# A transformer block with conditioning: the attention branch's gate moved from VectorE to ScalarE and GpSimd in six of eight superblocks

## What was changed

For the branches of superblocks 0 to 5, ScalarE reads ps_b, adds the bias and writes zT; GpSimd multiplies zT by the gate in place. The branches of superblocks 6 and 7 stay with VectorE. On TensorE the branch transposes move behind the queries for t = 2 to 6.

```diff
+        GATE_POOL = NS - 2
...
+            def gate_branch(t):
+                z = per_batch(zT[:, :])
+                if t == 0:
+                    pool.wait_ge(ada_ready, 2)
+                pool.wait_ge(z_raw, t + 1)
+                pool.tensor_tensor(z, z, ada(GATE1, t), ALU.mult).then_inc(z_ready, 1)
...
                 if t > 0:
                     rstd_units(t + 3)
                     normalize(t + 3)
+                if 0 < t <= GATE_POOL:
+                    gate_branch(t - 1)
...
                 prob_transposes(n - 1, 1)
-                if t > 1:
+                if t == NS - 1:
                     branch_transposes(t - 2)
...
                 if t + 1 < NS:
                     project_q(t + 1)
+                    if t > 1:
+                        branch_transposes(t - 2)
...
+            def take_branch(t):
+                act.wait_ge(wo_ps, t + 1)
+                if t:
+                    act.wait_ge(zT_ps, t)
+                else:
+                    act.wait_ge(obias_ready, 1)
+                nc.scalar.activation(zT[:, :], ps_b[:, :], ACT.Identity, bias=obias[:, :]).then_inc(z_raw, 1)
...
                 exps(n + 1)
                 if t + 2 < NS:
                     mask_k(t + 2)
+                if t <= GATE_POOL:
+                    take_branch(t - 1)
                 if t == 4:
                     act.wait_ge(w1_in, 16)
...
-                gate1(t - 1)
+                if t > GATE_POOL:
+                    gate1(t - 1)
                 normalize_heads(n)
```

More of the change, by code:

```diff
@@ L135, in dit_block @@
             "attn_ready"))
-        (attnT_ps, attnT_ready, wo_ps, z_ready, zT_ps, x2_ready) = map(sem, (
-            "attnT_ps", "attnT_ready", "wo_ps", "z_ready", "zT_ps", "x2_ready"))
+        (attnT_ps, attnT_ready, wo_ps, z_raw, z_ready, zT_ps, x2_ready) = map(sem, (
+            "attnT_ps", "attnT_ready", "wo_ps", "z_raw", "z_ready", "zT_ps", "x2_ready"))
         (ff_ps, hid_hi_ready, hid_ready, w2_ps, z2_ready, z2T_ps, y_ready, y_out) = map(sem, (
```

## The program it belongs to

```python
ada = (c @ W_ada + b_ada)[:, None, :]
shift1, scale1, gate1, shift2, scale2, gate2 = jnp.split(ada, 6, axis=-1)
h = _layernorm(x) * (1.0 + scale1) + shift1
Q, K, V = h @ Wq + bq, h @ Wk + bk, h @ Wv + bv      # 16 heads of 8
attn = softmax(Q K^T / sqrt(8), over the 32 keys)
attn_out = (attn @ V) @ Wo + bo
x = x + gate1 * attn_out
h = _layernorm(x) * (1.0 + scale2) + shift2
return x + gate2 * (gelu(h @ W1 + b1) @ W2 + b2)
```

## Baseline

| | before |
|---|---|
| time, median of 3 runs (lowest, highest) | 159.41 us (157.31, 753.84) |
| profiled execution: its own time | 157.37 us |
| profiled execution: span of the trace | 155.6 us |
| TensorE matmuls busy | 142.5 us (92%) |
| VectorE busy | 135.2 us (87%) |
| ScalarE busy | 116.5 us (75%) |
| GpSimd busy | 109.0 us (70%) |
| TensorE clock granted | 0.9 or more of full speed in all 40 slices |

### One profiled run, no edit

The page is one execution under the profiler, slowest core; times in us unless marked ns, Lnnn a source line. Parts: engine busy times, 40 slices in busy tenths (PEclk is TensorE's granted clock), DMA queues, the critical chain, the costliest instruction groups (busy, mean ns, idle before and its releaser), DMA issues.

```text
span 155.6 us, 5420 instructions
## 1 busy us (share of the span) xinstructions
PE 142.5 (92%) x2135; PEld 105.4 (68%) x2135; DVE 135.2 (87%) x303; ACT 116.5 (75%) x191; POOL 109.0 (70%) x117
## 2 busy tenths in 40 slices
PE   5977779978999999989999899999989999999992
PEld 4843356755777767777686777676868677888861
DVE  4997997897799899989999999967999999966863
ACT  1889836866877878878888468998697967798950
POOL 8789997546584785837977879965489999837000
PEclk9999999999999999999999999999999999999999
DMA  4960263074544564455445300000012020201213
GB/s 133 283 177 2 60 155 80 0 159 125 99 112 92 91 152 84 82 152 92 86 95 84 86 6 0 0 4 0 9 60 72 0 67 0 67 16 55 67 49 88
DMA packets 13543, 11.83 MB, mean 76 GB/s; under 512 B 1855, under 2 KB 11342, under 8 KB 13518
## 3 DMA queue, kind: packets, MB, share of 16 engines
q1 hardware_dynamic: 12158, 10.24, 28.5%
q10 hardware_dynamic: 1360, 1.25, 2.7%
HBM read 3.35 MB, written 2.10 MB: 35 GB/s over the span
## 4 chain that ended last, share of the span: by engine, by line
PE 64%; DVE 12%; issue 6%; ACT 5%; POOL 4%; ACTq 3%; DMA 2%; SPq 1%; DVEq 0%; POOLq 0%
PE ps_s L475 9%; PE ps_o L503 6%; DVE hid_lo L1003 6%; PE ps_p L489 6%; PE ps_b L521 4%; PE ps_x L489 3%; ACTq L191 3%; PE ps_q L430 2%; PE ps_q L433 2%; PE ps_q L431 2%; PE ps_p L548 2%; PE ps_b L527 2%; PE ps_b L516 2%; PE ps_k L423 2%; PE ps_k L430 2%
## 5 line engine op out<-in xcount | busy, mean ns | idle before, releaser
L1003 DVE TENSOR_TENSOR hid_lo<-hid,hid_hi 128x512 fp32r<-128x512 f32 x32 | 27.6, 871 | 4.0 <-ACT hid L818 3.8
L337 POOL TENSOR_TENSOR h_lo<-hT,h_hi 128x512 fp32r<-128x512 f32 x14 | 18.8, 1344 | 11.8 <-ACT h_hi L807 11.8
L954 DVE TENSOR_REDUCE smax<-ps_s 128x32 f32<-128x1024 f32 x16 | 19.6, 1223 | 3.5 <-PE ps_s L475 3.2
L333 POOL TENSOR_TENSOR hT<-hT,adaT 128x512 f32<-128x512 f32 x15 | 17.2, 1146 | 5.4 <-DVE hT L938 4.9
L961 DVE TENSOR_TENSOR sdif<-ps_s,smax 128x1024 f32<-128x1024 f32 x16 | 19.6, 1222 | 0.5
L280 POOL TENSOR_TENSOR rstd<-var,minus_half 128x4 f32<-128x4 f32 (+1 forms) x17 | 18.4, 1084 | 1.9 <-DVE var L930 0.7
L793 ACT ACTIVATE probT<-ps_p 128x512 f32<-128x512 f32 x19 | 11.4, 598 | 11.1 <-PE ps_p L489 10.9
L475 PE MATMUL ps_s<-kexp,qT 64*32 64x256 f32 x512 | 17.6, 382 | 2.3 <-issue 0.9
L786 ACT ACTIVATE prob<-sdif 128x1024 f32<-128x1024 f32 x16 | 17.0, 1060 | 2.3 <-DVE sdif L961 2.3
L320 POOL TENSOR_TENSOR xn<-xn,rstd 128x512 f32<-128x512 f32 x15 | 17.3, 1156 | 1.1
L314 POOL TENSOR_TENSOR xn<-x_sb,mv 128x512 f32<-128x512 f32 x15 | 17.0, 1135 | 0.0
(11 more groups left out here) (179 smaller groups left out, 380.9 us busy)
## 6 DMA issues: line engine op xcount, KB each, us to landing
kexp<-kTm SPq DMA_DIRECT2D x49, 64.0 KB
vexp<-vx SPq DMA_DIRECT2D x32, 72.0 KB, 2.5
x_sb<-in_x_dram SPq DMA_DIRECT2D x7, 256.0 KB, 3.9
out_dram<-x_sb SPq DMA_DIRECT2D x7, 256.0 KB, 2.3
w_sb<-in_L_cond_W_dram SPq DMA_DIRECT2D x2, 256.0 KB, 3.2
kexp<-kTm ACTq DMA_DIRECT2D x7, 64.0 KB
x_sb<-in_x_dram SPq DMA_DIRECT2D x2, 128.0 KB, 2.8
wada_sb<-in_L_cond_W_ada_dram ACTq DMA_DIRECT2D x1, 256.0 KB, 3.8
```

Source lines behind the costliest of these rows:

```text
L333: pool.tensor_tensor(h, h, ada(SHIFT2 if u >= NS else SHIFT1, u % NS), ALU.add).then_inc(h_ready, 1)
L337: pool.tensor_tensor(h_lo[u % 2][:, :], hT[u % 2][:, :], h_hi[u % 2][:, :], ALU.subtract).then_inc(hlo_ready, 1)
L954: nc.vector.tensor_reduce(smax[n % 2][:, :], pair_heads(ps_s), axis=AX.X, op=ALU.max).then_inc(max_ready, 1)
L1003: nc.vector.tensor_tensor(hid_lo[:, c, :], hid[:, c, :], hid_hi[:, c, :], ALU.subtract).then_inc(hid_lo_ready, 1)
```

## On the chip

The kernel now needs 0.66% more time.

The changed kernel took 158.8 us (median of 20 runs, 156.72 to 161.43); the kernel before, run beside it, 158.45 us (median of 20, 156.72 to 753.84). The executions of both kernels fall into faster and slower ones; the ratio of the faster ones, after to before, is 1.0066 with a 95% interval of 1.0034 to 1.0099, while the profiled execution of after is one of the slower ones (159.56 us, span 157.8 us). So the change made the kernel slower by about 0.66%: 0.0066 x 157.4 = 1.0 us. Only part of the 2.2 us by which the span of after exceeds that of before belongs to the change. The shortest execution took 156.72 us in both kernels, so the 1.0 us is a difference of averages and not a cost of every execution.

What follows compares the result with a forecast made beforehand. The prediction took TensorE's own in-order work to bound the attention stage; freeing VectorE gains about 0, and 0.35 us (ScalarE) + 0.3 us (GpSimd) = +0.6 us on 157.4 us gives 158.0 us, range 156.8 to 159.8 us.

Steps and rivals of the forecast that it cites:

- The sum: Whole kernel: 0.35 + 0.3 = +0.6 us on the 157.4 us of the profiled run, giving 158.0 us.
- The gate taken off VectorE gains nothing: VectorE, six superblocks: the 0.72 us gate mostly becomes idle time; path gain about 0, not 4.3 us.
- ScalarE's pass overruns its gap in stage 5 by 0.35 us: ScalarE, fifth superblock: 0.7 us pass plus a 0.63 us weight split, only 0.34 us waiting; overrun about 0.35 us.
- GpSimd's shift starts nearly 1 us late: GpSimd, L330: behind the product and 1.28 us low weights, starts near 80.75 in place of 79.77.
- That costs 0.3 us, through ScalarE's rounding and the copies behind it: GpSimd's delay holds up ScalarE's rounding of h, in order before a probability copy: about 0.3 us.
- The two terms: ScalarE's overrun in the fifth superblock, 0.35 us, and GpSimd's delay through ScalarE's rounding, 0.3 us; sum +0.6 us.
- the ScalarE term: ScalarE's added pass overruns its gap in the fifth superblock: about 0.35 us.
- the GpSimd term: GpSimd's late list holds up ScalarE's rounding of h before a probability copy: about 0.3 us.
- A slower way: ScalarE overruns by about 0.6 us in all six superblocks, delaying probability copies: about 161.5 us; slower by over 2%, chance 0.07.
- The attention stage is bound by TensorE's own work: Attention stage, 71.5 to 82.5 us: matmul column busy all 11.00 us, so TensorE's in-order, unchanged work sets the time.

## Review

### Why the prediction was wrong, and where it was right

The prediction said that the change would cost 0.6 us on 157.4 us: 158.0 us, range 156.8 to 159.8. Measured were 158.8 us, and a loss of 0.66%, clear of noise, or 1.0 us. The median fell into the range, but the named time was too low, for two reasons. The sum was put on the profiled execution of the kernel before (157.37 us), one of its shorter ones: the median of before is 158.45 us, and against that 158.0 us names a faster kernel where a slower one was measured. And GpSimd's delay, sized at 0.3 us, costs 0.77 us where it can be read.

**The main cause of the loss: GpSimd runs out of slack where two gate products meet the low parts of the feed-forward weights.** Stage 5 gets a product of 1.05 us ahead of a low part of 1.30 us, and the shift behind them starts 0.84 us late. GpSimd does not make that up: the delay passes through the rounding of h, its low part, the reciprocal root and the normalization to the normalized block that TensorE must transpose one stage later. SyncE starts eight transfers per superblock that spread the keys (key spreads). With two of the eight left out, so that landing keys hide nothing, TensorE waited 0.64 us for GpSimd's normalization (0.19 us without the change), 0.15 us for the second product, and 0.28 us for ScalarE's copy of the attention; the changed kernel then took 0.8% longer than the kernel before with the same spreads left out. With the gates of superblocks 4 and 5 back on VectorE the ratio to before was 1.0006; with only these two moved it was 1.005; with all six moved but the low weights on VectorE it was 1.0016. Each of these intervals is about 0.4% wide to either side, so it is the three ratios together with the waits that carry the cause.

Point by point:

- *The gate taken off VectorE gains nothing.* Right. VectorE's maximum waited for scores 0.24 us before and 0.32 us after, and moving the gates of superblocks 0 to 3 alone made no difference that can be measured (1.0006).
- *ScalarE's pass overruns its gap in stage 5 by 0.35 us.* Too large. The pass took 0.69 us, but behind it and the split of the weight the next copy of probabilities started only 0.07 us late, and TensorE's values were not held up. The estimate laid full durations end to end; successive ScalarE instructions start 0.57 us apart here (78.24 and 78.81).
- *GpSimd's shift starts nearly 1 us late.* Right, 0.84 us.
- *That costs 0.3 us, through ScalarE's rounding and the copies behind it.* This is the step that failed, by being cut short. The path that it names is there: with two key spreads per superblock left out, TensorE waited 0.28 us for the copied attention, and the time between the scores of halves 13 and 14 (second half of superblock 6, first of 7) grew by 0.27 us; with all spreads in place it waited 0.21 us for the same copy. But the delay was followed over one hop only. GpSimd's own list goes on to the normalization that TensorE transposes in the next stage, and that part, together with the second product, was 0.50 us between the scores of halves 14 and 15. 0.27 + 0.50 = 0.77 us in one pair of traces, where the keys are not in the way; the term was sized 0.3 us.
- *The two terms add up to 0.6 us.* That this lies near the measured 1.0 us is partly luck: the ScalarE term was 0.28 us too large and the GpSimd term 0.47 us too small, and the two errors work against each other.
- *A slower way: ScalarE overruns in all six superblocks, 161.5 us.* It did not happen: the four gates moved alone cost nothing. Six times 0.6 us on 157.4 us would also be 161.0 us, not 161.5.
- *The attention stage is bound by TensorE's own work.* Only half true. The matmul column was 11.00 of 11.00 us busy between 71.5 and 82.5 us, yet the kernel before became 0.9% faster when SyncE issued six instead of eight key spreads, with every matmul left in. The twelve spreads of a superblock (four of values, eight of keys) take 8.99 us in before (75.74 to 84.73), of a stage of about 9.8 us, and the scores start 1.8 us after the last. The Trainium skill, "Perfetto Trace Analysis", section "Identifying the Most-Contended Engine", warns that matmul busy time is not a good measure of how close TensorE is to roofline and points to the busy share of the weight loads, among others. The trace agrees, with weight loads busy for only 7.90 us in the same 11.00 us.

The transfer queue also decides how much of GpSimd's lateness shows in one execution, as keys that land late hide it. The 1.0 us is an average over such cases. How it splits between them was not measured, nor how often executions of either kernel hold a pause of 1.7 to 2.2 us between like matmuls, as two of the eight traces do.

### What to carry to other kernels

When work moves to an engine that is busy only 70% of the time, follow that engine's list in order from the added instruction until it has an idle gap as long as what was added; every consumer on the way, also one stage later, gets the delay. Look for the stage in which one-time work already fills the gap, and leave that stage out of the move: four gates moved for free within the noise, and the last two alone cost 0.5%. A trace with one prominent wait is not yet a cause. Here it was a wait for landed keys. Taking that wait away in both kernels and comparing them showed that it was common to both and not the cause of the difference.

### What the runs showed of the hardware that was not expected

**A spread's issue is not small beside its transfer.** The issue of one key or value spread (a transfer that spreads a superblock's keys or values) held SyncE's queue for 0.59 us (median), at times up to 1.81 us, while the whole way to landing took 2.3 us (median of keys) in after. The Trainium skill, "DMA: Bandwidth & Descriptors", section "Issuing engines are not separate DMA queues", calls the time to initiate a transfer usually small relative to the transfer. Here it is a quarter of it, and twelve in a row fill most of a stage (8.99 of 9.8 us). Why single issues take up to three times as long was not found out.

**VectorE and GpSimd hold each other up, and one of them pays.** In one place of the feed-forward stage, which no kernel here changed, both start at once. Timeline of before, then of after:

```profile
140.11 0.69 DVE L1003 TENSOR_TENSOR hid_lo<-hid,hid_hi 128x512 fp32r<-128x512 f32 x1
140.12 1.59 POOL L333 TENSOR_TENSOR hT<-hT,adaT 128x512 f32<-128x512 f32 x1 [2.43 <-DVE hT L938]
```

```profile
141.85 1.05 POOL L335 TENSOR_TENSOR hT<-hT,adaT 128x512 f32<-128x512 f32 x1 [2.43 <-DVE hT L961]
141.86 1.59 DVE L1026 TENSOR_TENSOR hid_lo<-hid,hid_hi 128x512 fp32r<-128x512 f32 x1
```

One of the two takes 1.59 us, instead of 0.69 us for VectorE or 1.05 us for GpSimd. In these two traces it is the one that starts 0.01 us later. That held in three more; in two they start at the same time, and in one (the kernel before with fewer spreads) GpSimd starts 0.01 us earlier and still takes 1.60 us. So what decides was not found out. In the four traces in which VectorE pays, the program takes 65.0 to 65.2 us from the scores of half 15 to the end; in the four in which GpSimd pays, 64.5 to 64.6 us. VectorE pays in after, but also in the kernel before with the new TensorE order alone, and GpSimd pays with only gates 4 and 5 moved, so in these traces it does not go with the change. The Trainium skill, "GPSIMD Engine Reference", section "Specifications", says that GpSimd's SBUF interfaces are shared with VectorE, with contention when the VectorE instruction has two SBUF inputs. `hid_lo` has two, and the trace agrees.

**TensorE sometimes stops in the middle of like matmuls.** The chain of after has such a pause after 54 of the 64 value matmuls of half 0, with nothing in the profile that it waits for:

```profile
24.86 1.68 issue
```

The kernel before with fewer key spreads has one of 2.22 us (at 25.31) in the same place, and none of the other six traces has one there. Behind the 2.22 us the granted clock was 0.60 of full speed from 27.5 to 29.5 us and 0.55 from 29.5 to 31.5 us, so mostly at its lower level of 1.2 GHz; behind the 1.68 us it was 1.00. The new TensorE order alone has a pause of 1.81 us at 56.62, but between values and scores, where landed keys are waited for. These three are also the three longest profiled executions (158.93 to 159.70 us; the other five took 156.74 to 157.37 us). So such pauses make single profiles differ by more than the change does. Their cause stays open.
